# Third layernorm by a centred, already turned x2, with the deviation applied at the end

### What is the reference?

```python
x = x + cross_attention(_layernorm(x), ctx_1024, ...)       # 16 heads, 257 keys -> x1
# selective scan on u = _layernorm(x1)
delta = softplus(u @ W_x[:, :64] @ W_dt + b_dt)
dA_cumsum = exp(suffix sums of delta * A)
y = einsum(cumsum(delta * u * B * dA_cumsum) / (dA_cumsum + 1e-12), C)
x = x + (y + u * D) @ W_out + b_out                         # -> x2
# binary-weight network on h = _layernorm(x2)
h = concatenate([h, -h])
h = s0 * (h @ (k0 ? 1 : -1)); h = relu(h) * 2               # 512 -> 1024
h = s1 * (h @ (k1 ? 1 : -1)); h = relu(h) * 2               # 1024 -> 1024
x = x + s2 * (h @ (k2 ? 1 : -1))                            # 1024 -> 256

def _layernorm(x, eps=1e-05):
    return (x - mean(x)) / sqrt(var(x) + eps)
```

### What does the change do?

The output weight and the bias are centred over their output channels once (mean subtracted), and so is x1, by the mean that the second norm already has. Products with them give x2 minus its mean, already turned, in bank 2, and `x3` is taken from there without dividing by the deviation. The deviation multiplies the network's output at the end, together with the scales; relu and the products are homogeneous in a positive factor per row. The untransposed x2 is still summed in bank 7, for the statistics and the residual, which are computed between the first and second hidden layer on VectorE and ScalarE. The skip term u * D no longer goes through `dw` (D times `wout`), but is added to y in banks 0 and 1 through a diagonal matrix made on GpSimd. Three calls of `keep_awake` and the transposes of the third norm go.

```diff
...
@@ -312,6 +319,9 @@
             pool.wait_ge(sig["ctx_lo"], TB)
             for c in range(DC):
                 diagonals(c)
+            for c in range(DC):
+                pool.tensor_scalar(diag_d[:, c, :], ident, cols["d_skip"][:, c:c + 1], 1.0, ALU.mult, ALU.mult) \
+                    .then_inc(sig["diag_d_ready"], 1)
             pool.wait_ge(sig["k1_in"], 16)
             pool.wait_ge(sig["qk_summed"], PAIRS)
             pool.wait_ge(sig["sign_ready"], 2)
...
@@ -533,11 +543,8 @@
             pe.wait_ge(sig["wx_in"], 16)
             two(bank(5, 2 * NS), lambda k: xn2T[:, k, :], lambda k: wx_bc[:, k, :]).then_inc(sig["bc_summed"], 1)
 
-            pe.wait_ge(sig["dw_ready"], DC)
-            two(bank(7, D), lambda k: xn2T[:, k, :], lambda k: dw[:, k, :], stop=False)
-
             pe.wait_ge(sig["x1b_ready"], 1)
-            pe.matmul(bank(7, D), ident, x1b[:], start=False, stop=False)
+            pe.matmul(bank(7, D), ident, x1b[:], start=True, stop=False)
             keep_awake(WARM[4], 1)
 
             pe.wait_ge(sig["tri_in"], 16)
...
@@ -579,10 +586,10 @@
 
             pe.wait_ge(sig["diag_ready"], DC)
             pe.wait_ge(sig["rT_ready"], 1)
-            def turn_and_add(part, first=False, end=False):
+            def turn_and_add(part, end=False):
 
                 for c in range(DC):
-                    last = pe.matmul(bank(c, P), part[:, c * P:(c + 1) * P], ident, start=first, stop=end)
+                    last = pe.matmul(bank(c, P), part[:, c * P:(c + 1) * P], ident, start=False, stop=end)
                 return last
 
             decay_logs(1)
...
@@ -591,9 +598,12 @@
             numerators(1)
             numerators(2)
 
+            pe.wait_ge(sig["diag_d_ready"], DC)
+            for c in range(DC):
+                pe.matmul(bank(c, P), diag_d[:, c, :], xn2T[:, c, :], start=True, stop=False)
             pe.wait_ge(sig["part_dve"], 1)
             for i in range(2):
-                turn_and_add(parts_of_y[0][:, i, :], first=(i == 0))
+                turn_and_add(parts_of_y[0][:, i, :])
             numerators(3)
             pe.wait_ge(sig["part_pool"], 1)
             for i in range(2):
...
@@ -609,20 +619,23 @@
                     pe.wait_ge(sig["terms_ready"], CH)
                 last = turn_and_add(terms[CH - 1][:, n, :], end=(n == NCH - 1))
             last.then_inc(sig["y_turned"], 1)
-            keep_awake(WARM[5], 2)
+
+            pe.wait_ge(sig["x1c_ready"], 1)
+            for c in range(DC):
+                pe.matmul(bank(X2T, P, c * P), x1c[:, c * P:(c + 1) * P], ident, start=(c == 0), stop=False,
+                          skip_group_check=True)
+            pe.wait_ge(sig["wout_c_ready"], DC)
             pe.wait_ge(sig["yT_ready"], 1)
+            for c in range(DC):
+                for k in range(DC):
+                    last = pe.matmul(bank(X2T, P, c * P), wout_c[:, k, c * P:(c + 1) * P], yT[:, k, :], start=False,
+                                     stop=(k == DC - 1), skip_group_check=True)
+            last.then_inc(sig["x2T_summed"], 1)
             two(bank(7, D), lambda k: yT[:, k, :], lambda k: wout[:, k, :], start=False).then_inc(sig["out_summed"], 1)
-
-            keep_awake(WARM[6], 1)
 
             def parts(t, c):
                 return t[:, c].rearrange("p e n -> p (e n)")
 
-            pe.wait_ge(sig["xn3_ready"], 1)
-            for c in range(DC):
-                last = pe.transpose(bank(0, P, c * P), xn3[:, c * P:(c + 1) * P], ident)
-            last.then_inc(sig["xn3_turned"], 1)
-            keep_awake(WARM[7], 1)
             pe.wait_ge(sig["w0_ready"], 1)
             pe.wait_ge(sig["x3_lo"], 1)
             for i, (first, n) in enumerate(H1_GROUPS):
...
@@ -649,6 +662,8 @@
                     if c == FC - 1:
                         last.then_inc(sig["h_summed"], 1)
             for i in range(2, len(H2_GROUPS)):
+                if i == 2:
+                    pe.wait_ge(sig["x2_ready"], 1)
                 if i == 3:
                     pe.wait_ge(sig["h_lo"], len(H1_GROUPS))
                 for j in range(H2_GROUPS[i][1]):
...
@@ -758,8 +773,16 @@
 
             act.wait_ge(sig["wout_in"], 16)
             for c in range(DC):
-                act.activation(dw[:, c], wout[:, c], ACT.Copy, scale=cols["d_skip"][:, c:c + 1]) \
-                    .then_inc(sig["dw_ready"], 1)
+                act.activation(wout_c[:, c], wout[:, c], ACT.Copy, scale=-1.0 / D, accum_out=wout_mean[:, c:c + 1]) \
+                    .then_inc(sig["wout_mean"], 1)
+            act.wait_ge(sig["bout_in"], 16)
+            act.activation(bout_c[:], bout[:], ACT.Copy, scale=-1.0 / D, accum_out=bout_mean[:]).then_inc(sig["bout_mean"], 1)
+            act.wait_ge(sig["wout_mean"], DC)
+            for c in range(DC):
+                act.activation(wout_c[:, c], wout[:, c], ACT.Identity, bias=wout_mean[:, c:c + 1]) \
+                    .then_inc(sig["wout_c_ready"], 1)
+            act.wait_ge(sig["bout_mean"], 1)
+            act.activation(bout_c[:], bout[:], ACT.Identity, bias=bout_mean[:]).then_inc(sig["bout_c_ready"], 1)
             act.wait_ge(sig["wc_summed"], 1)
             act.copy(wc[:].rearrange("p c n -> p (c n)"), bank(3)).then_inc(sig["wc_ready"], 1)
             act.wait_ge(sig["a_rows_in"], 16)
...
@@ -819,10 +842,8 @@
                 inverses(c)
             act.wait_ge(sig["y_turned"], 1)
             act.copy(yT[:], ps[:, 0:DC, 0:P]).then_inc(sig["yT_ready"], 1)
-            inverse_deviation(2)
-
-            act.wait_ge(sig["xn3_turned"], 1)
-            act.copy(x3[:, :, 0, :], bank(0, D).rearrange("p (c n) -> p c n", c=DC)).then_inc(sig["x3_hi"], 1)
+            act.wait_ge(sig["x2T_summed"], 1)
+            act.copy(x3[:, :, 0, :], bank(X2T, D).rearrange("p (c n) -> p c n", c=DC)).then_inc(sig["x3_hi"], 1)
 
             def low_parts_sums(i):
                 act.wait_ge(sig["h_summed"], i + 1)
...
@@ -841,17 +862,23 @@
                     if i % n:
                         hidden_high(i - 1)
                 hidden_high(n * layer + n - 1)
+                if layer == 0:
+                    inverse_deviation(2)
 
         @block.vector
         def _(dve):
             dve.memset(idle[:], 0.0).then_inc(sig["idle_set"], 1)
 
-            def layernorm(i, rows, ready, dst, keep=None):
-
-                dve.wait_ge(sig[ready], 16 if i == 0 else 1)
+            def statistics(i, rows):
+
                 dve.bn_stats(stats[:, i, :], rows).then_inc(sig[f"stats{i + 1}_ready"], 1)
                 dve.wait_ge(sig[f"stats{i + 1}_ready"], 1)
                 dve.bn_aggr(mv[:, i, :], stats[:, i, :]).then_inc(sig[f"var{i + 1}_ready"], 1)
+
+            def layernorm(i, rows, ready, dst, keep=None):
+
+                dve.wait_ge(sig[ready], 16 if i == 0 else 1)
+                statistics(i, rows)
                 if keep is not None:
                     dve.tensor_copy(keep, rows).then_inc(sig[f"x{i}_ready"], 1)
                     dve.wait_ge(sig[f"x{i}_ready"], 1)
...
@@ -974,6 +1001,9 @@
             first_difference(1)
 
             layernorm(1, bank(2, D), "attn_summed", xn2[:], keep=x1[:])
+            dve.wait_ge(sig["bout_c_ready"], 1)
+            dve.scalar_tensor_tensor(x1c[:], x1[:], mv[:, 1, 0:1], bout_c[:], ALU.subtract, ALU.add) \
+                .then_inc(sig["x1c_ready"], 1)
             dve.wait_ge(sig["xn2_turned"], 1)
             dve.tensor_copy(xn2T[:].rearrange("p c n -> p (c n)"), bank(0, D)).then_inc(sig["xn2T_ready"], 1)
 
...
@@ -1031,9 +1061,8 @@
                     dve.tensor_tensor(parts_of_y[0][:], terms[0][:, 0:2], terms[0][:, 2:4], ALU.add) \
                         .then_inc(sig["part_dve"], 1)
 
-            layernorm(2, bank(7, D), "out_summed", xn3[:], keep=x2[:])
             dve.wait_ge(sig["x3_hi"], 1)
-            dve.tensor_tensor(x3[:, :, 1, :], bank(0, D).rearrange("p (c n) -> p c n", c=DC),
+            dve.tensor_tensor(x3[:, :, 1, :], bank(X2T, D).rearrange("p (c n) -> p c n", c=DC),
                               x3[:, :, 0, :].bitcast(F32), ALU.subtract).then_inc(sig["x3_lo"], 1)
 
             def hidden_whole(i):
...
@@ -1058,10 +1087,17 @@
                     if i % n:
                         hidden_low(i - 1)
                 hidden_low(n * layer + n - 1)
+                if layer == 0:
+                    dve.wait_ge(sig["out_summed"], 1)
+                    statistics(2, bank(7, D))
+                    dve.tensor_copy(x2[:], bank(7, D)).then_inc(sig["x2_ready"], 1)
+                    dve.wait_ge(sig["scale_ready"], 1)
+                    dve.wait_ge(sig["rstd3_ready"], 1)
+                    dve.tensor_tensor(out_scale[:], scale[:, 2:3], rstd[:, 2:3], ALU.mult).then_inc(sig["out_scale_ready"], 1)
             dve.wait_ge(sig["mlp_summed"], 1)
-            dve.wait_ge(sig["scale_ready"], 1)
+            dve.wait_ge(sig["out_scale_ready"], 1)
             dve.wait_ge(sig["x2_ready"], 1)
```

(19 more changed lines are left out.)

### What does the profiler show before the change?

How to read it: one execution, slowest core, us unless ns; L and a number is a source line. 1 busy time by engine, 2 the same in 40 slices (tenths; PEclk the granted TensorE clock), 3 DMA queues, 4 the chain that set the end, 5 groups by cost and what they waited for, 6 DMA issues and landing times.

```text
span 116.6 us, 1813 instructions; the slowest of 8 cores (109.0 to 116.6 us)
## 1 busy us (share of the span) xinstructions
PE 105.5 (91%) x667; PEld 87.6 (75%) x669; DVE 69.1 (59%) x153; ACT 56.0 (48%) x125; POOL 36.3 (31%) x33
## 2 busy tenths in 40 slices
PE   5979904999899999999999999989999999999990
PEld 2449804999799999999798747735879974799990
DVE  0324289368999977866434554286999504482551
ACT  4200734178329589767960010298985211472430
POOL 1000087913999200000000260998764400000000
PEclk9999975578888888888888888888888888888887
DMA  3799989999986000000000000000000000000001
GB/s 72 147 318 294 237 275 369 329 287 318 334 265 272 11 0 0 0 6 0 0 0 0 0 0 0 0 6 0 0 0 0 0 0 0 0 6 0 0 0 48
DMA packets 4314, 10.47 MB, mean 90 GB/s; under 512 B 721, under 2 KB 1618, under 8 KB 3794
## 3 DMA queue, kind: packets, MB, share of 16 engines
q1 hardware_dynamic: 4306, 10.36, 28.9%
HBM read 10.23 MB, written 0.13 MB: 89 GB/s over the span
## 4 chain that ended last, share of the span: by engine, by line
PE 77%; DMA 8%; DVE 6%; SPq 4%; issue 1%; ACT 1%
PE ps L374 21%; DMA ctxT_raw<-in_ctxT 8%; PE ps L639 8%; PE ps L576 7%; PE ps L381 6%; PE ps L366 5%; PE ps L585 5%; PE ps L367 4%; PE ps L448 4%; PE ps L555 4%; PE ps L488 4%; SPq L268 4%; DVE qk_lo L886 3%; PE ps L664 2%; PE ps L410 2%; PE ps L451 2%
## 5 line engine op out<-in xcount | busy, mean ns | idle before, releaser
L381 PE MATMUL ps<-idle 128*128 128x512 bf16 x37 | 13.0, 495 | 1.5 <-DVE idle L847 1.2
L698 ACT ACTIVATE probs<-ps,neg_max 128x257 f32<-128x257 f32 x16 | 7.7, 487 | 10.0 <-DVE neg_max L898 9.9
L374 PE MATMUL ps<-ctxT_hi,qk_hi 128*128 128x258 f32 x32 | 8.3, 346 | 4.4 <-DVE qk_lo L886 4.4
L324 POOL TENSOR_SCALAR w<-w_raw,sign 128x2048 fp32r<-128x2048 f32 x1 | 2.0, 1970 | 27.8 <-DVE w_raw L942 27.8
L924 DVE SCALAR_TENSOR_TENSOR zT<-last_probs,rows,ps 128x256 f32<-128x256 f32 x16 | 6.9, 473 | 6.1 <-PE ps L374 6.1
L288 POOL TENSOR_TENSOR ctxT_lo<-ctxT_raw,ctxT_hi 128x516 fp32r<-128x516 f32 x4 | 5.1, 1283 | 14.8 <-DVE ctxT_hi L894 14.8
L374 PEld LDWEIGHTS ps<-ctxT_hi,qk_hi 128*128 128x128 f32 x32 | 6.0, 234 | 4.9 <-DVE qk_lo L886 4.6
L381 PEld LDWEIGHTS ps<-idle 128*128 128x128 bf16 x39 | 4.4, 118 | 6.5 <-issue 5.1
L639 PE MATMUL ps<-h,w 128*128 128x256 f32 x64 | 9.0, 305 | 0.0
L639 PEld LDWEIGHTS ps<-h,w 128*128 128x128 f32 x64 | 8.7, 219 | 0.2 <-DVE h L1051 0.2
L576 PE MATMUL ps<-driven,tri_b 128*128 128x256 f32 x32 | 8.8, 437 | 0.0
(11 more groups left out here) (145 smaller groups left out, 258.8 us busy)
## 6 DMA issues: line engine op xcount, KB each, us to landing
ctxT_raw<-in_ctxT SPq DMA_DIRECT2D x4, 258.0 KB, 9.7
wq<-in_wq SPq DMA_DIRECT2D x2, 512.0 KB, 5.6
wkT<-in_wk SPq DMA_DIRECT2D x2, 512.0 KB, 8.4
ctx_raw<-in_ctx SPq DMA_DIRECT2D x4, 256.0 KB, 10.9
wv<-in_wv SPq DMA_DIRECT2D x1, 1024.0 KB, 14.1
wo<-in_wo SPq DMA_DIRECT2D x1, 1024.0 KB, 16.2
k<-in_k SPq DMA_DIRECT2D x1, 1024.0 KB, 16.2
a_rows<-in_a_rows SPq DMA_DIRECT2D x1, 1024.0 KB, 7.7
```

The source lines that it names most:

```text
L374: last = pe.matmul(dst, lhs[i](k), rhs[j](k), start=(n == 0), stop=(n == 5))
L381: pe.matmul(bank(b), idle[:, 0:P], idle[:], start=True, stop=True)
L698: last = act.activation(probs[u % PB][:, gi, 0:SK], bank(2 * (u % 2) + gi, SK), ACT.Exp, bias=neg_max[:, u % PB, gi:gi + 1], accum_out=row ...
```

### How fast was the old version?

| what | us |
|---|---|
| median of 3 runs (110.57 to 117.97) | 117.42 |
| span of the profiled execution, slowest core (core 2, granted clock 0.815) | 116.6 |
| span of the quickest core (core 4, granted clock 0.964) | 109.0 |
| PE busy on the slowest core | 105.5 (91%) |
| DVE busy | 69.1 (59%) |
| ACT busy | 56.0 (48%) |
| POOL busy | 36.3 (31%) |
| idle matmuls, L381, x37 | 13.0 |

### What did the forecast say?

A chain through several engines, not any engine's throughput, sets the end where the change acts; -2.6 - 0.5 + 0.3 = -2.8 us at the low clock, -2.4 us at the high; likeliest 114.7 us, range 107.7 to 115.9.

### Did it help?

Run time went down by 2.6%.

The median is 111.95 us (107.59 to 115.51, 4 runs), beside 114.09 us (110.57 to 117.97, 4 runs) for the kernel before on the same chip. The ratio is 0.974 with a 95% interval of 0.9685 to 0.9795: 2.6% faster, or 2.9 us of 110.7. Both medians mix executions in which some cores are held at a granted clock near 0.81 with executions in which none is, so they are not subtracted here; the ratio compares only the latter, two on each side (110.57 and 110.75 us against 108.75 and 107.59).

The account below looks back on a forecast made before the run.

Parts of the forecast that it names:

- The main cause: Between output projection and first gating multiplication: the third norm's wait goes, 2.6 us on the slowest core, 2.3 on core 4.
- The hidden places: Untransposed projection (about 1.1 us) hides under cast and subtraction; statistics and deviation (about 1.8 us) fit behind the first hidden layer.
- The skip term on TensorE: Skip matmuls leaving the chain win 0.5 us (slowest core) or 0.1 (core 4); diagonal products lose 0.3 on the slowest.
- The strongest way to the other side: Statistics and deviation collide with the second layer, pauses lower PE's clock: all gain lost and 0.6 us more, 118.0 us.

### Why was the prediction right, and where it was not?

**The main cause, right.** The third norm's wait was on the path, and the change took it off. Between the copy into yT and the first product of the network lie 4.86 us before and 2.66 us after, 2.20 us less, while every other distance from the second norm to the start of the last instruction on VectorE (y_out) is the same within 0.1 us. The prediction said 2.3 us for a core at the high clock: the cast stood 2.29 us behind the start of the statistics before and follows the sum at once after. The missing 0.1 us is that the product with yT now starts 0.51 us after the copy begins, in place of 0.42. With statistics, copy and deviation alone put back ahead of the cast, and TensorE's instructions untouched, the stretch took 4.62 us and the kernel ran at 0.9912 of the kernel before in place of 0.974 (0.972 when measured again). That shows that a wait there is paid in full, and that TensorE's transposes and idle matmuls, which that run leaves out too, were worth at most the 0.24 us that stayed won. In that run 1.12 us of the wait are statistics and deviation and 0.91 us are the unturned product ahead of them; that scaling and turning made up the other half before is read from the rows and was not tried by itself. With the last fifteen idle matmuls left out of the kernel before, its first layer still started 4.86 us after the copy on the four cores whose transposes ran at the full clock.

**The hidden places, right.** The unturned product, forecast to hide behind cast and subtraction, does run beside them (90.85 to 91.87, first layer at 92.03). The statistics and the deviation, moved behind the first layer, were forecast at 1.8 us in a gap that they nearly fill; they take 1.47 us (96.74 to 98.21), and ScalarE is through 0.42 us and VectorE 0.56 us before they are needed.

**The skip term on TensorE, nearly right.** Its 1.15 us of products leave TensorE's chain, but at the high clock TensorE then waits for delta, and the diagonal products fall into a pause ahead of the first partial sum, which shrank from 0.72 to 0.29 us. I forecast 0.1 us, and the distances show 0.0. The 0.5 us won and 0.3 us lost that I counted on a core at the low clock were not seen, since no profile after shows a core at that clock.

**The term that was missing: the added work on GpSimd.** The prediction has no term for making the two diagonal matrices. They do not lie on the path, but they move what follows on GpSimd by 0.78 us, and with it which of its instructions VectorE meets. Before, three of eight pairs of probability scalings took some 1.7 us; after, as a rule two. From the second pair of scalings to the second norm's statistics it was 34.6 us before and 34.06 us after, 0.54 us less. With the diagonals made later and nothing else changed, the third slow pair was back on all cores, that stretch was 34.6 us again on six of eight, the mean core span was 0.8 us longer (106.25 against 105.5 us, standard error 0.2) and the ratio 0.9824 in place of 0.974. In the third slow pair, as a rule, each scaling ends 0.15 us after an instruction of GpSimd, the first after one that makes weights, the second after the sum of two operands in SBUF, and on one core, where that sum came later, the first alone is held back; in the changed kernel the pair starts 0.15 us before a weights instruction ends and takes its usual 0.63 us.

The page "SBUF — State Buffer" of the Trainium skill, section "SBUF: two separate sides", says that VectorE and GpSimd share a pair of ports, which a VectorE instruction in a 2-port mode or one of GpSimd holds whole while the other blocks, the first to start going first. The trace agrees in that the stretched scalings end 0.15 us after GpSimd's instruction, and in that GpSimd's weights instruction took 1.39 in place of 1.19 us beside the scaling that was not held back. It differs in that this scaling, by the recorded starts, began 0.13 us after the weights instruction; in which mode the scalings run no run here shows.

**The sum.** 2.20 us from the norm's wait, 0.54 us from GpSimd's order and 0.25 us behind the start of VectorE's last instruction (from the start of y_out to the end of the span: 2.89 us on the mean of the four high-clock cores before, 2.64 us after) make 3.0 us, against 2.9 us by the ratio and 3.1 us, standard error 0.2, on the mean core. The same terms fit the other kernels: 0.24, 0.54 and 0.2 us, together 1.0 us, with the deviation put back, where the ratio of 0.9912 says 1.0 us; 0.54 us less 0.06 us with the skip term alone changed, where the ratio of 0.9952 says 0.5 us. The last 0.25 us are there, within 0.05, in all three kernels with the deviation applied at the end of the network (2.64 to 2.69 us on the mean of their cores) and not in those with the old norm (2.84 to 2.91 us); what causes them was not tried. So the forecast of 2.4 us at the high clock, without GpSimd's term, was 0.5 us too small. The likeliest time of 114.7 us assumed that most executions would have cores held at the low clock; two of the four had, and the median fell between, at 111.95 us. That it fell within the range of 107.7 to 115.9 us says little for the mechanism, as the range had to hold both clocks.

**The strongest way to the other side did not come.** I feared collisions with the second layer and a lower clock once the idle matmuls were gone. The change leaves TensorE hardly a pause to fill: it is busy 2.41 of the 2.66 us between copy and first layer, and the granted clock stays at 1.0. That the danger was real shows in the kernel before without its last fifteen idle matmuls: the clock fell to 0.50 before or in the first layer, which took 2.55 to 3.55 us in place of 1.95, and the kernel was slower by 1.9% (0.2 to 3.5). The page "TensorE: Matmul & The Clock Gate", section "What's actually happening", of the Trainium skill describes a gate on TensorE's clock that is set by how busy it has recently been; these rows agree with it.

### What carries over to other kernels?

A norm's statistics need not stand before the product that uses the normalised rows: centre the weights once, let the factor per row ride through homogeneous layers, and apply it at the end, in a gap that an engine really has. Take idle matmuls out only where real work takes their place. And count for each added instruction on GpSimd not only its time but what it pushes beside VectorE's work; a shift of 0.78 us there was worth 0.54 us, a quarter of the main gain.

### What did the runs show of the hardware that was not expected?

- An order on GpSimd alone moved a stretch of 34.06 us by 0.54 us. A VectorE scaling (128x257 fp32, in SBUF) that takes 0.36 us alone took 0.98 to 1.23 us when it started 0.12 to 0.37 us into a weights instruction of GpSimd of 1.20 us, and ended 0.15 us after it; one that started 0.15 us before such an instruction's end took 0.36 us.
- The granted clock fell on all eight cores once 1.13 us of products in 1.56 us were followed by pauses of 1.85 and 1.01 us with only the transposes between them: on four cores by the end of the first pause, on three only within the first layer. Yet with 2.40 us of products in 2.51 us ahead of it, a single pause of 2.12 us left the clock at 1.00 and the first layer at 1.99 us, the length that it has at the full clock.
- ScalarE's activation with an accumulated sum is followed by an instruction of its own (ACTIVATION_READ_ACCUMULATOR, 0.21 us). On core 7 of the kernel after the six preparing activations and three such reads take 2.5 us, from 55.40 to 57.90, and ScalarE still waits 3.77 us for the second norm's statistics after them.
